# Next group's projections inside the last two steps of a group, in two attention stages

### Which function is being tuned?

```python
# second attention (inside _L1_attn_ref)
qkv = (x @ W_qkv + b_qkv).reshape(B, D, 3, H, p).transpose(2, 0, 3, 1, 4)
q, k, v = (qkv[0], qkv[1], qkv[2])
scores = jax.nn.softmax(jnp.einsum('bhip,bhjp->bhij', q, k), axis=-1)
out = jnp.einsum('bhij,bhjp->bhip', scores, v)
return out.reshape(B, D, N)

# third attention (inside _L2_attn_ref); _lora_linear(x, W, b, A, B) = x @ W.T + b + 2 * (x @ A.T @ B.T)
energy = jnp.einsum('nqhd,nkhd->nhqk', Q, K) / jnp.sqrt(jnp.float32(HEAD_DIM))
attn = jax.nn.softmax(energy, axis=-1)
out = jnp.einsum('nhqk,nkhd->nqhd', attn, V).reshape(N, S, EMBED)
return _lora_linear(out, Wo, bo, Ao, Bo)
```

### Which lines change?

A new function `attn8_steps` does the work of `attn8_stage` for the second and the third attention; the fourth (with rotary tables) keeps the old one. The projections of q and k, their `high` parts and their `split` move from the start of a group to steps 7 and 8 of the group before, four in each, and those of v to the end of the group before. The copy of the tokens into `xs` moves to step 2 of the group before. The output projection of the third attention is issued after the v projection of the next group, and VectorE adds it to `x` after the first maxima of that group. The first and the last group are written out, and the loop covers the six between. The helpers left out here are as in the old function.

```diff
+def attn8_steps(nc, R, name, W, scale, project=False):
...
+        def pipeline(engine, body):
+            body(0, True, False)
+            with engine.Fori(1, NG - 1) as g:
+                body(g, False, False)
+            body(NG - 1, False, True)
...
+            def project_qk(g, tiles):
+                if 0 in tiles:
+                    pe.wait_ge(xs_ready, START + g + 1)
+                    pe.wait_ge(max_ready, START + g * 16)
+                for i in tiles:
+                    if i >= 4:
+                        pe.wait_ge(qk_ready, START + g * 8 + i - 3)
+                    pe.matmul(s_ps[:, i % 4, :], (wq if i < 4 else wk)[:, i % 4, :], xs[:, :], start=True, stop=True).then_inc(proj_done, 1)
+            def project_v(g):
+                for t in range(4):
+                    mm = pe.matmul(m_ps[:, t * D:(t + 1) * D], xs[:, t * 128:(t + 1) * 128], wv[:, :], start=True, stop=True)
+                mm.then_inc(v_done, 1)
+            def group(g, first, last):
+                scores(g, 0)
+                turn_max(g, 0, first)
+                for u in range(9):
+                    if u < 7:
+                        scores(g, u + 1)
+                    elif not last:
+                        project_qk(g + 1, range(4) if u == 7 else range(4, 8))
+                    if u in out_slots and (project or not first):
+                        pe.wait_ge(q2_ready, START + g * 8 + u + 1)
+                        turn_out(g if project else g - 1, out_slots[u])
+                    if u < 8:
+                        turned_scores(g, u, 0)
+                    if u > 0:
+                        values(g, u - 1)
+                    if u < 8:
+                        turned_scores(g, u, 1)
+                    if u > 0:
+                        turn_values(g, u - 1)
+                    if u < 7:
+                        turn_max(g, u + 1, first)
+                if project:
+                    pe.wait_ge(q2_ready, START + g * 8 + 8)
+                    pe.wait_ge(ot_ready, START + g * 2 + 1)
+                    turn_out(g, 1)
+                    pe.wait_ge(ot_ready, START + g * 2 + 2)
+                if not last:
+                    project_v(g + 1)
+                if project:
+                    pe.matmul(st_ps[:, 0, :], wo[:, :], ot[:, :], start=True, stop=True).then_inc(y_done, 1)
+            project_qk(0, range(8))
+            project_v(0)
+            pipeline(pe, group)
+            if not project:
+                for b in range(2):
+                    pe.wait_ge(q2_ready, START + NG * 8)
+                    pe.wait_ge(x_added, START + (NG - 1) * 2 + b)
+                    turn_out(NG - 1, b)
...
+            def copy_tokens(g):
+                act.activation(xs[:, :], xn[:, at_group(g)], ACT.Copy).then_inc(xs_ready, 1)
+            def high_parts(g, tiles):
+                for i in tiles:
+                    if i >= 2:
+                        act.wait_ge(qk_ready, START + g * 8 + i - 1)
+                    act.wait_ge(proj_done, START + g * 8 + i + 1)
+                    act.activation(high[:, i % 2, :], s_ps[:, i % 4, :], ACT.Identity, bias=low_bias[:, i:i + 1],
+                                   scale=low[:, i // 4:i // 4 + 1]).then_inc(high_ready, 1)
+            def group(g, first, last):
+                for u in range(9):
+                    if u < 8:
+                        exps(g, u, (0, 1))
+                    if u >= 7 and not last:
+                        high_parts(g + 1, (0, 1) if u == 7 else (4, 5))
+                    if u > 0:
+                        act.wait_ge(pv_done, START + g * 32 + 4 * u)
+                        act.activation(otr[:, :], o_rows, ACT.Copy).then_inc(otr_ready, 1)
+                    if u < 8:
+                        exps(g, u, (2, 3))
+                    if u >= 7 and not last:
+                        high_parts(g + 1, (2, 3) if u == 7 else (6, 7))
+                    if u == 2 and not last:
+                        act.wait_ge(v_done, START + g + 1)
+                        copy_tokens(g + 1)
+            copy_tokens(0)
+            high_parts(0, range(8))
+            pipeline(act, group)
...
+            def keep_out(g, b):
+                ve.wait_ge(ot_done, START + g * 2 + b + 1)
+                if project:
+                    ve.tensor_copy(ot[:, b * SEQ:(b + 1) * SEQ], m_ps[:, 256:512]).then_inc(ot_ready, 1)
+                else:
+                    xa = x[:, bass.ds(g * GT + b * SEQ, SEQ)]
+                    ve.tensor_tensor(xa, xa, m_ps[:, 256:512], ALU.add).then_inc(x_added, 1)
+            def add_bias(g):
+                ve.wait_ge(v_done, START + g + 1)
+                vbb = vb[:, :].rearrange("p (h d) -> p h d", h=HEADS)
+                for t in range(4):
+                    vv = ve.tensor_tensor(v[:, t, :, 0:8], m_ps[:, t * D:(t + 1) * D].rearrange("p (h d) -> p h d", h=HEADS), vbb, ALU.add)
+                vv.then_inc(v_ready, 1)
+            def add_projected(g):
+                ve.wait_ge(y_done, START + g + 1)
+                ve.tensor_scalar(yt[:, :], st_ps[:, 0, :], wob[:, 0:1], None, ALU.add).then_inc(aux, 1)
+                ve.wait_ge(aux, START + g + 1 + 4 * nw)
+                ve.tensor_tensor(x[:, at_group(g)], x[:, at_group(g)], yt[:, :], ALU.add).then_inc(x_added, 1)
+            def group(g, first, last):
+                pair_maxima(g, 0, 0)
+                pair_maxima(g, 0, 1)
+                split_maxima(g, 0)
+                if project and not first:
+                    add_projected(g - 1)
+                for u in range(9):
+                    if u < 8:
+                        ve.wait_ge(mt_done, START + g * 8 + u + 1)
+                        if u >= 2:
+                            ve.wait_ge(st_done, START + g * 32 + 4 * u - 4)
+                        a = u % 4
+                        ve.tensor_tensor(q2[:, u % 2, :], qk[:, a, (u // 4) * SEQ:(u // 4 + 1) * SEQ], mt_ps[:, 0:SEQ], ALU.add).then_inc(q2_ready, 1)
+                    if u < 7:
+                        pair_maxima(g, u + 1, 0)
+                        pair_maxima(g, u + 1, 1)
+                        split_maxima(g, u + 1)
+                    elif not last:
+                        if u == 8:
+                            ve.wait_ge(st_done, START + g * 32 + 32)
+                        split(g + 1, 0 if u == 7 else 4)
+                        split(g + 1, 1 if u == 7 else 5)
+                    if u > 0:
+                        normalise(g, u - 1, first)
+                    if u >= 7 and not last:
+                        split(g + 1, 2 if u == 7 else 6)
+                        split(g + 1, 3 if u == 7 else 7)
+                    if u in out_slots and (project or not first):
+                        keep_out(g if project else g - 1, out_slots[u])
+                if project:
+                    keep_out(g, 1)
+                if not last:
+                    add_bias(g + 1)
+            for i in range(8):
+                split(0, i)
+            add_bias(0)
+            pipeline(ve, group)
+            if project:
+                add_projected(NG - 1)
...
-            attn8_stage(nc, R, "attn1", {"low": IN["c_low"], **{k: IN[f"a1_{k}"] for k in ("wq", "wk", "wv", "vb", "qkb")}}, 1.0)
+            attn8_steps(nc, R, "attn1", {"low": IN["c_low"], **{k: IN[f"a1_{k}"] for k in ("wq", "wk", "wv", "vb", "qkb")}}, 1.0)
...
-            attn8_stage(nc, R, "attn2", {"low": IN["c_low"], "lora": True, **{k: IN[f"a2_{k}"] for k in ("wq", "wk", "wv", "vb", "qkb", "wo", "wob", "lora_a", "lora_b")}},
+            attn8_steps(nc, R, "attn2", {"low": IN["c_low"], "lora": True, **{k: IN[f"a2_{k}"] for k in ("wq", "wk", "wv", "vb", "qkb", "wo", "wob", "lora_a", "lora_b")}},
...
```

213 lines of the change are left out of this document (added).

### Where does the old version spend its time?

One profiled execution on the slowest core, in us unless ns is written; L12 is line 12 of the kernel. 1 busy time (PEld: TensorE's weight loads), 2 busy tenths in 40 slices (PEclk: granted clock), 3 DMA queues, 4 the chain that ended last, 5 costly groups with the idle time before them and its releaser, 6 DMA issues. The chain is left out here.

```text
span 7478.9 us, 243241 instructions
## 1 busy us (share of the span) xinstructions
PE 6351.2 (85%) x103082; PEld 3724.7 (50%) x103082; DVE 4127.6 (55%) x6547; ACT 3126.9 (42%) x5611; POOL 1356.9 (18%) x1171
## 2 busy tenths in 40 slices
PE   7997998777998899799889988997899777698676
PEld 3444665224664566366546645664666222355222
DVE  3444112764664566366546645664676476244776
ACT  4554333553444344444434443444343454323333
POOL 2322000002331233033213312331232000000111
PEclk9999999888999999899989999998999877899877
DMA  0000000001221222022212211221222000000000
GB/s 26 0 0 18 5 0 4 10 11 45 61 62 30 52 62 64 21 57 64 51 28 62 62 35 44 62 62 28 57 62 59 5 0 6 17 0 3 5 0 11
DMA packets 489392, 233.64 MB, mean 31 GB/s; under 512 B 101640, under 2 KB 482192, under 8 KB 488472
## 3 DMA queue, kind: packets, MB, share of 16 engines
q1 hardware_dynamic: 489248, 231.48, 12.6%
HBM read 35.46 MB, written 4.19 MB: 5 GB/s over the span
## 5 line engine op out<-in xcount | busy, mean ns | idle before, releaser
L1700 DVE TENSOR_TENSOR ffn_mn<-ffn_s_ps,ffn_tab 128x1024 f32<-128x1024 f32 x768 | 887.5, 1218 | 267.0 <-ACT ffn_sq L1561 266.8
L1667 POOL TENSOR_TENSOR ffn_qr<-ffn_mn 128x512 f32<-128x512 f32 x384 | 479.9, 1272 | 2283.9 <-PE ffn_s_ps L1399 2246.5
L1365 PE MATMUL ffn_s_ps<-ffn_xs,ffn_wp 128*128 (+1 forms) x1536 | 755.6, 637 | 121.4 <-ACT ffn_xs L1548 66.8
L1567 ACT ACTIVATE ffn_ot<-ffn_st_ps 128x512 f32<-128x512 f32 x384 | 210.9, 595 | 1103.7 <-PE ffn_st_ps L1422 1103.7
L1399 PE MATMUL ffn_s_ps<-ffn_kr,ffn_qr 32*32 32x64 f32 x49152 | 604.1, 229 | 62.9 <-issue 62.9
L1399 PEld LDWEIGHTS ffn_s_ps<-ffn_kr,ffn_qr 32*32 32x32 f32 x49152 | 542.9, 104 | 133.2 <-issue 111.9
L452 ACT ACTIVATE attn_e<-attn_st_ps 128x512 f32<-128x512 f32 x768 | 416.8, 595 | 376.7 <-PE attn_st_ps L372 373.4
L1718 DVE TENSOR_REDUCE ffn_mx<-ffn_s_ps 128x16 f32<-128x1024 f32 x192 | 235.1, 1225 | 587.5 <-PE ffn_s_ps L1399 587.5
L1365 PEld LDWEIGHTS ffn_s_ps<-ffn_xs,ffn_wp 128*128 128x128 f32 x1536 | 293.0, 201 | 492.0 <-issue 451.1
L1561 ACT ACTIVATE ffn_sq<-ffn_s_ps 128x1024 f32<-128x1024 f32 x384 | 392.6, 1025 | 304.6 <-PE ffn_s_ps L1365 304.4
L1051 PE MATMUL ffn_h_ps<-ffn_xs,ffn_w 128*128 128x512 f32 x1024 | 485.1, 621 | 33.6 <-ACT ffn_xs L1092 25.3
(11 more groups left out here) (261 smaller groups left out, 11004.5 us busy)
## 6 DMA issues: line engine op xcount, KB each, us to landing
ffn_vw<-ffn_vs SPq DMA_DIRECT2D x1152, 130.0 KB
ffn_vw<-ffn_vs SPq DMA_DIRECT2D x384, 65.0 KB
ffn_vw<-ffn_vs SPq DMA_DIRECT2D x384, 32.5 KB
ffn_wp<-f_wp SPq DMA_DIRECT2D x25, 256.0 KB, 2.7
ffn_w<-f_w SPq DMA_DIRECT2D x3, 2048.0 KB
ffn_wm<-f_wm SPq DMA_DIRECT2D x6, 580.5 KB, 3.7
ffn_wp<-f_wp SPq DMA_DIRECT2D x25, 128.0 KB, 2.5
ffn_wo<-f_wo SPq DMA_DIRECT2D x24, 128.0 KB, 2.0
```

What stands on the lines that cost most here:

```text
L1365: mm = pe.matmul(s_ps[:, 2 * a + z, :], w_qk[:, a, z, :], xs[:, at_group(g)], start=True, stop=True)
L1667: add = pool.tensor_tensor(dst, two(mn[:, a, 0, z, :]), two(mn[:, a, 1, 1 - z, :]), ALU.add)
L1700: op = ve.tensor_tensor(both(mn[:, a, k, :, :]), both(s_ps[:, 2 * a:2 * a + 2, :]), tab[:, a, k, :, :].unsqueeze(2).to_broadcast([128, 2, ...
```

### What were the times without the change?

| | before |
|---|---|
| median of 3 runs | 7491.04 us |
| lowest, highest | 7487.15, 7498.25 us |
| the profiled execution, its own time | 7480.99 us |
| its span | 7478.9 us |
| mean granted TensorE clock | 0.915 of full |
| TensorE matmuls, busy | 6351.2 us (85%) |
| VectorE, busy | 4127.6 us (55%) |
| ScalarE, busy | 3126.9 us (42%) |
| GpSimd, busy | 1356.9 us (18%) |

### What was expected?

It took a serial chain between groups, not an engine, to bound the kernel where the change acts; 7 x 2.0 + 7 x 2.5 gave about 31 us off 7491, so 7460 us, between 7432 and 7487.

### Faster or slower?

The kernel needs nearly the same time, 0.24% less.

| | after | before, same chip |
|---|---|---|
| median | 7474.66 us | 7491.87 us |
| lowest, highest | 7459.21, 7479.13 us | 7487.15, 7498.25 us |
| ratio | 0.9976, 95% interval 0.9967 to 0.9985 | |
| the profiled execution, its own time | 7467.64 us | |
| its span | 7465.3 us | |

A forecast was written before the change was run, and what follows sets the result against it.

The forecast's parts named there:

- the forecast saving: Whole kernel: seven boundaries in each of two attentions, 7 x 2.0 + 7 x 2.5, about 31 us off 7491.
- A serial chain bounds the boundary: Between two groups TensorE projects, ScalarE makes high parts, VectorE splits, in turn; the change removes part of this, not all.
- The 12.5 to 12.8 us forecast: At a boundary, from step 7's exponentials to the last split, with ScalarE and VectorE alternating in fixed order: 12.5 to 12.8 us.
- the tail forecast at 5.04 us: At a boundary, last splits to the next group's first exponential: 5.04 us stays, since the next scores wait for all eight.
- Step 7 starts 1.1 to 2.8 us later: Four projections ahead of step 7's transposed scores in TensorE's order delay its exponentials by 1.1 to 2.8 us.
- eight take 6.12 us: TensorE at a boundary: eight projections were read as taking 6.12 us, the basis for step 7's delay.
- 2.0 and 2.5 us a boundary: Saving at each of seven boundaries per stage: 2.0 us in the second attention, 2.5 us in the third.
- the forecast had 0.6 us: Second attention: low end of the 0.6 to 2.4 us saved against the two boundaries measured.
- The rival: Steps 7, 8 and 2: lower clock, projection delay and token copy cost 1 us more a boundary than freed; slower, chance 0.06.

### Why was the prediction right, and where a step of it failed?

The prediction named 7460 us in a range of 7432 to 7487 us and faster as the likeliest, by the moved projections. The time, 7474.66 us, lies in the range and on the forecast side, but about half of the forecast saving came (17 of 31 us), and most of it not for the reason given. That the side was right is luck: without the effect described next the same change gained nothing.

**The main cause.** The gain of about 18 us is mostly not in the attentions. The change writes out the code of a group three times (first group, loop, last group), so TensorE's program grows, and the second feed-forward stage, whose code is the same, begins at another place: at instruction 4034 of the program in place of 3363, by a count of four instructions for an fp32 matmul (two matmul instructions, each with its weight load), two for a transpose or a bf16 matmul and one for the rest; that is 194 in place of 35 within blocks of 256. There TensorE stands still for issue (for nothing that the profile shows) less: among the 256 score matmuls of the last but one unit (512 tokens, four heads) of layer 4 it waited 1.75 us once, where it was 3.36 us in two waits, and all six layers show one wait in place of two. The stretch between the two attentions took 4223.7 us before and 4207.7 us after. The causal test is the changed kernel with 97 instructions more on TensorE at the start of that stage, which bring it back to place 35: it took 7490.12 us, ratio to the kernel before 1.0009 (0.9998 to 1.0020), and its stretch 4232.3 us; the extra instructions themselves put off the stage's first matmul by only 1.0 us. The old order of work with the group written three times, so with the new place and no moved projection, took 7475.15 us, ratio 0.9985 (0.9976 to 0.9995). The mean stretch is 4216.0 us in four kernels at place 194 and 4227.8 us in three at place 35, so the new place is worth 11.8 us of it; the rest of the 18 us is not attributed. One run does not fit: with the change in the second attention alone, also at place 194, the stretch was short (4216.1 us) but the ratio was 1.0003 (0.9994 to 1.0011).

The waits lie 128 matmuls apart, each with its weight load, which is 256 instructions. The Trainium skill, Runtime: NRT & Kernel Launch, section Instruction fetch mechanics, says that an engine's instructions are fetched in blocks of 256 and that "Branching breaks sequential prefetch". The distance of the waits agrees with blocks of 256, and so does their shift: from place 35 to 194 they move from 88 and 216 matmuls to 136, and with 60 instructions more ahead of the stage, at place 254, to 106 and 234, in all six layers each time. That these waits are fetches is an inference, as no row of a trace shows a fetch.

**A serial chain bounds the boundary, and the change takes links out of it: right as far as it goes.** The stretch from step 7's first exponentials to the next group's first, as a mean over seven boundaries, fell from 20.4 to 17.0 us in the second attention and from 24.4 to 20.4 us in the third. The 12.5 to 12.8 us forecast from step 7's exponentials to the last of the additions that make `qk` were 12.14 us (1606.00 to 1618.14), and the tail forecast at 5.04 us was 5.09 us. But ScalarE's wait just before this stretch grew from 0.9 to 3.7 us and from 1.5 to 4.5 us, so the two together fell by only 0.6 us in the second attention and 1.0 us in the third, in the profiles of the two kernels.

**Step 7 starts 1.1 to 2.8 us later, since "eight take 6.12 us": the step that failed.** The row that this was read from shows eight matmul instructions in 6.12 us, but each fp32 projection is two of them, so the row is the four q projections alone, at a granted clock of 0.59. Four take 3.70 us with the clock at 0.99 of full, where half of a row of eight would have been less than 2 us. Step 7's delay was mis-sized: ScalarE's wait grew by 2.8 us a boundary in the second attention and 3.0 us in the third, at or above the top of the forecast and far from the 1.1 us that it had for the full clock. That took back most of what the removed links gave. With the projections issued after the turned scores and the values this wait was 0.77 to 1.07 us again in the second attention, and the two attentions took 798.5 us, against 816.0 and 808.1 us in two profiles of the change's order. That puts the place in TensorE's order at 10 to 18 us, but those two profiles differ by 8 us themselves, and the times do not confirm it (ratio 0.9971, 0.9961 to 0.9981, against 0.9976 for the change).

**2.0 and 2.5 us a boundary: too much, and the steps gave some back.** The 2.0 us came from two boundaries of the kernel before, 19.22 and 23.07 us long, and leans on the longer one; the seven there were 19.2, 23.1, 18.9, 19.1, 20.8, 23.1 and 18.8 us, so four of the seven were about as short as the first, for which the forecast had 0.6 us. Measured from the start of VectorE's addition for the turned queries of one step to that of another, summed over the seven boundaries, as the mean of three profiles with each order of work: in the second attention the stretch from step 7 to the next group's step 0 fell from 140.8 to 136.6 us, 0.6 us a boundary, and that from step 0 to step 7 grew from 208.2 to 215.3 us, 1.0 us a group. In the third it fell from 171.5 to 162.4 us, 1.3 us a boundary, and the steps grew from 191.8 to 194.1 us. A possible reason, not shown, is the clock. In a steady group of the changed second attention the first 16 us ran at 0.50, that is 1.2 GHz:

```profile
1572.00:1588.00 16.00, 13.27 (x108) 4.40 (x108) 11.51 (x24) 8.88 (x17) 0.00 (x0) 0.50 0.00 0
1588.00:1600.80 12.80, 9.91 (x118) 3.80 (x114) 10.98 (x28) 7.52 (x16) 0.00 (x0) 0.90 0.18 20
```

The Trainium skill, TensorE: Matmul & The Clock Gate, Part 1, says that the default state is throttled and activity releases it; this trace agrees, as TensorE was busy for 1.94 of the 6.4 us before the clock fell. Ten matmuls more in each group, put there to keep TensorE busy, left four groups in a row at 51.0 to 51.1 us. Another possible reason is the token copy, 0.63 us of ScalarE, now in step 2; its share was not measured.

The sum of both attentions was 816.0 us with the change and 808.1 us with it and the code moved back, against 813.2 us before. That the third attention gains some 7 us (over seven groups 356.5 against 363.3 us) and the second loses some 3 us (351.9 against 349.0 us) is what the profiles suggest. The times do not confirm it: with the change in the third alone the ratio was 0.9999 (0.9989 to 1.0009). Nor do the parts add up exactly: with the change in the second alone, at the new place, the ratio was 1.0003 (0.9994 to 1.0011), where the place alone would give about 12 us off; in that profile the third attention, whose order was the old one, took 420.9 us against 412.3 us before, which stays unexplained.

**The other side.** The rival had the clock fall further in the steps and the copy delay step 2, for 7505 us. The clock of the second attention did fall in the profile of the change, from 0.80 to 0.77, and that stage did get 4.1 us longer, but the third did not; in the profile with the code moved back the second attention had 0.80 and 396.9 us.

### What carries over to other kernels?

When a change alters the length of a program, compare the stages that it does not touch first, stretch by stretch; if the gain is there, add instructions ahead of them to bring the code back to its old place, and see whether the gain goes. Before pricing a group of matmuls from a row, divide its count by the matmuls that the code issues: an fp32 matmul here is two matmul instructions. Work that is moved into the slack of one engine should be placed in the order of the others behind whatever feeds the critical engine: four projections ahead of the scores made ScalarE wait 2.8 us longer, and behind them they did not. When a saving is read from two boundaries, look at the others too before multiplying.

### What did the runs show of the hardware?

- TensorE waits for issue at fixed places of a stage's code, 128 matmuls with their loads (256 instructions) apart, 0.9 to 2.7 us each. In the last scores of a layer they come in all six layers after the same number of matmuls and move with the number of instructions ahead of the stage: after 88 and 216 of the 256 matmuls when the stage begins at instruction 35 of a block of 256, after 136 at 194 (in two layers of one kernel a shorter one, 0.4 to 0.6 us, after 8 as well), and after 106 and 234 at 254.
- Such a wait can cost more than its own length where the clock falls behind it: four matmuls of the output projection took 3.11 us after waits of 0.90 and 2.46 us, in a stretch with a granted clock of 0.56, and 1.88 us at 1.00 after one of 1.75 us.
- An fp32 matmul of 128x512 stands in the profile as two matmul instructions: four projections are a row of x8, 3.70 us at a clock of 0.99.
- The groups of the changed second attention took 51.2 us each, six in a row within 0.5 us, with the same pattern of clock, and those of the third attention before the change 51.2 us, six in a row within 0.05 us, though their work differs. With ten matmuls more a group it was 51.0 to 51.1 us again. Another profile of the same order of work had 46.8 to 51.1 us. The cause stays open.
